# Fractional Fourier transforms as one plain float32 product instead of three rounded ones

**Trace summary.** How to read it: one execution, slowest core, us unless ns; L and a number is a source line. 1 busy time by engine, 2 the same in 40 slices (tenths; PEclk the granted TensorE clock), 3 DMA queues, 4 the chain that set the end, 5 groups by cost and what they waited for, 6 DMA issues and landing times. The chain is left out here.

```text
span 3940.5 us, 153302 instructions
## 1 busy us (share of the span) xinstructions
PE 3632.6 (92%) x52140; PEld 2392.3 (61%) x52140; DVE 3496.3 (89%) x8793; ACT 2801.6 (71%) x5882; POOL 1832.4 (47%) x1928
## 2 busy tenths in 40 slices
PE   3679999999999999999999999999999999999887
PEld 2556665666666566665666666566665666666544
DVE  4479998999989999998999989899998999989876
ACT  1377777777767777776777777677776777777774
POOL 1134454554535455454544545455453544545444
PEclk9999999999999999999999999999999999999999
DMA  4578786987869698796978879698786978867764
GB/s 138 170 215 236 208 258 187 262 222 231 244 189 261 181 262 240 209 256 176 267 212 239 243 200 263 179 264 225 227 252 178 264 201 245 241 188 222 198 168 121
DMA packets 798054, 860.76 MB, mean 218 GB/s; under 512 B 63590, under 2 KB 661300, under 8 KB 797172
## 3 DMA queue, kind: packets, MB, share of 16 engines
q1 hardware_dynamic: 797172, 849.82, 76.5%
HBM read 576.81 MB, written 272.76 MB: 216 GB/s over the span
## 5 line engine op out<-in xcount | busy, mean ns | idle before, releaser
L766 PE MATMUL bank<-tb,u 96*32 96x256 f32 x27648 | 1680.9, 388 | 42.9 <-DVE arena L1462 42.7
L1183 POOL TENSOR_TENSOR arena<-arena 32x512 f32<-32x512 f32 x512 | 669.9, 1308 | 1485.3 <-ACT arena L1000 1379.1
L766 PEld LDWEIGHTS bank<-tb,u 96*32 96x32 f32 x27648 | 859.9, 111 | 690.4 <-issue 127.8
L1034 ACT ACTIVATE dr<-bank,b0c 32x128 f32<-32x128 f32 x1024 | 367.9, 359 | 519.5 <-PE bank L735 507.5
L749 PE MATMUL bank<-arena,cur_freq 101*32 101x512 f32 x2048 | 544.4, 608 | 0.0
L746 PE MATMUL bank<-arena,cur_fft 128*32 128x512 f32 x1024 | 538.5, 608 | 0.0
L735 PE MATMUL bank<-arena,cur_w 128*32 128x128 f32 x12288 | 449.4, 280 | 92.3 <-ACT arena L991 42.5
L1142 POOL TENSOR_TENSOR arena<-arena 128x1024 f32<-128x1024 f32 (+1 forms) x193 | 475.3, 2463 | 66.8 <-issue 59.9
L735 PEld LDWEIGHTS bank<-arena,cur_w 128*32 128x32 f32 x12288 | 358.3, 112 | 211.8 <-ACT arena L991 88.9
L1537 DVE TENSOR_SCALAR dr<-bank,b0c 32x128 f32<-32x128 f32 x1024 | 358.3, 350 | 29.7 <-PE bank L735 6.0
L1490 DVE TENSOR_TENSOR arena<-dr 96x384 f32<-96x384 f32 (+1 forms) x513 | 384.7, 750 | 0.0
(11 more groups left out here) (168 smaller groups left out, 7659.8 us busy)
## 6 DMA issues: line engine op xcount, KB each, us to landing
planes<-arena SPq DMA_DIRECT2D x512, 320.0 KB, 4.3
stat_raw<-in_x SPq DMA_DIRECT2D x192, 512.0 KB, 5.0
arena<-planes SPq DMA_DIRECT2D x256, 384.0 KB
arena<-in_x SPq DMA_DIRECT2D x704, 128.0 KB, 4.2
arena<-in_x SPq DMA_DIRECT2D x176, 384.0 KB, 4.6
out<-arena SPq DMA_DIRECT2D x176, 384.0 KB, 3.9
arena<-in_x SPq DMA_DIRECT2D x256, 256.0 KB, 4.0
arena<-planes SPq DMA_DIRECT2D x256, 256.0 KB
```

The source lines that it names most:

```text
L766: last = mm(bank[j * G:(j + 1) * G, w * 2 * N:(w + 1) * 2 * N], u2[:, m, dw, third * G:(third + 1) * G], tb[:, g % 2, m, 2 * quarter:2 * q ...
L1034: op = act.activation(dr[0:G, k * ROWS + r, :], ps_c0[p, 0:N], ACT.Identity, bias=b0c[0:G, 0:1])
L1183: pool.tensor_tensor(sq[G:2 * G, 0, :], sq[G:2 * G, 0, :], sq[G:2 * G, 1, :], ALU.add).then_inc(sum_sb, 1)
```

**Old kernel.**

| | before |
|---|---|
| median of 3 runs | 3938.69 us (3928.72 to 3941.45) |
| profiled execution | 3942.29 us, span 3940.5 us |
| TensorE (PE) busy | 3632.6 us, 92% |
| TensorE weight loads (PEld) | 2392.3 us, 61% |
| VectorE (DVE) busy | 3496.3 us, 89% |
| ScalarE (ACT) busy | 2801.6 us, 71% |
| GpSimd (POOL) busy | 1832.4 us, 47% |
| mean granted TensorE clock | 0.974 |

**Reference program.**

```python
def _frft_mat(Np, alpha):              # one matrix per image; alpha comes from a small MLP
    Evec = jnp.asarray(_dis_s_np(Np), dtype=jnp.complex64)
    ...
    return Np ** 0.5 * jnp.einsum('ji,bj,jk->bik', Evec, phase, Evec)

def _frft2d(x, Fh, Fw):
    xc = jnp.fft.fftshift(x, axes=(2, 3)).astype(jnp.complex64)
    out = jnp.einsum('bij,bcjk->bcik', Fh, xc)
    out = jnp.einsum('bcij,bjk->bcik', out, Fw)
    return jnp.fft.fftshift(out, axes=(2, 3))

Fre = _frft2d(x_05, _frft_mat(H, alpha), _frft_mat(W, alpha))
Mix = jnp.concatenate([Fre.real, Fre.imag], axis=1)
Mix = _group_conv(Mix, conv05_w * Y, conv05_b, 0)
IFRFT = jnp.abs(_frft2d(Fre_out, ...-alpha...)) / (H * W)
out = jnp.concatenate([x_0, IFRFT, x_1], axis=1)
out = conv(out, conv2_w) + conv2_b
return x + out
```

**Change tried.** The split tiles go. The transform in multiplies the float32 image by a float32 matrix `gmat`, the transform out multiplies the float32 half-way result `tsb` by it, each as one product with float32 operands. GpSimd's split, VectorE's low parts of the half-way result and of the matrix, and the semaphores between them are gone; ScalarE makes the same copies as before, into float32 tiles.

```diff
-        ghi = sb("ghi", [N, 3, N], F32R)
-        glo = sb("glo", [N, 3, N], F32R)
-        xhi, xlo = sb("xhi", [N, N], F32R), sb("xlo", [N, N], F32R)
-        thi, tlo = sb("thi", [N, 2, N], F32R), sb("tlo", [N, 2, N], F32R)
+        gmat = sb("gmat", [N, 3, N])
+        tsb = sb("tsb", [N, 2, N])
...
             def transforms_in(m, c):
                 f = m * S + c
                 if c == 0:
-                    pe.wait_ge(gl_sb, done(m))
-                pe.wait_ge(xs_sb, done(f))
-                pe.wait_ge(tl_sb, before(f))
-                mm(ps_t[:, 0:2 * N], xhi[:, :], ghi[:, 1:3, :], start=True, stop=False)
-                mm(ps_t[:, 0:2 * N], xhi[:, :], glo[:, 1:3, :], start=False, stop=False)
-                mm(ps_t[:, 0:2 * N], xlo[:, :], ghi[:, 1:3, :], start=False, stop=True)\
-                    .then_inc(t_ps, 1)
+                    pe.wait_ge(g_sb, done(m))
+                pe.wait_ge(raw_in[pair_slot(c)], pair_use(m, c) * 32)
+                pe.wait_ge(t_sb, before(f))
+                mm(ps_t[:, 0:2 * N], raw[pair_slot(c)][:, 0, c % 2, :], gmat[:, 1:3, :],
+                   start=True, stop=True).then_inc(t_ps, 1)
...
-                pe.wait_ge(tl_sb, done(f))
+                pe.wait_ge(t_sb, done(f))
                 pe.wait_ge(y_sb, before(f))
                 for part in range(2):
-                    cut = slice(1 - part, 3 - part)
-                    mm(ps_y[:, 0:2 * N], thi[:, part, :], ghi[:, cut, :],
-                       start=(part == 0), stop=False)
-                    mm(ps_y[:, 0:2 * N], thi[:, part, :], glo[:, cut, :], start=False, stop=False)
-                    last = mm(ps_y[:, 0:2 * N], tlo[:, part, :], ghi[:, cut, :],
-                              start=False, stop=(part == 1))
+                    last = mm(ps_y[:, 0:2 * N], tsb[:, part, :], gmat[:, 1 - part:3 - part, :],
+                              start=(part == 0), stop=(part == 1))
                 last.then_inc(y_ps, 1)
...
             def copy_g(m):
                 act.wait_ge(g_ps, done(m))
-                act.activation(ghi[:, 1:3, :], ps_t[:, 0:2 * N], ACT.Copy)
-                act.activation(ghi[:, 0, :], ps_t[:, N:2 * N], ACT.Copy, scale=-1.0)\
-                   .then_inc(gh_sb, 1)
+                act.wait_ge(y_ps, done(m * S - 1))
+                act.activation(gmat[:, 1:3, :], ps_t[:, 0:2 * N], ACT.Copy)
+                act.activation(gmat[:, 0, :], ps_t[:, N:2 * N], ACT.Copy, scale=-1.0)\
+                   .then_inc(g_sb, 1)
...
-                def high_t(f):
+                def keep_t(f):
                     act.wait_ge(t_ps, done(f))
                     act.wait_ge(y_ps, before(f))
-                    act.activation(thi[:, :, :], ps_t[:, 0:2 * N], ACT.Copy).then_inc(th_sb, 1)
+                    act.activation(tsb[:, :, :], ps_t[:, 0:2 * N], ACT.Copy).then_inc(t_sb, 1)
...
-            def split(m, c):
-
-                f, image = m * S + c, raw[pair_slot(c)][:, 0, c % 2, :]
-                pool.wait_ge(raw_in[pair_slot(c)], pair_use(m, c) * 32)
-                pool.wait_ge(t_ps, before(f))
-                pool.wait_ge(xs_sb, before(f))
-                pool.sem_inc(turns, 1)
-                pool.tensor_copy(xhi[:, :], image).then_inc(xh_sb, 1)
-                pool.wait_ge(xh_sb, done(f))
-                pool.tensor_tensor(xlo[:, :], image, xhi[:, :].bitcast(F32),
-                                   ALU.subtract).then_inc(xs_sb, 1)
...
-            def low_g(m):
-                dve.wait_ge(gh_sb, done(m))
-                tt(glo[:, 1:3, :], ps_t[:, 0:2 * N].rearrange("p (a b) -> p a b", a=2),
-                   ghi[:, 1:3, :].bitcast(F32), ALU.subtract)
-                stt(glo[:, 0, :], ps_t[:, N:2 * N], -1.0, ghi[:, 0, :].bitcast(F32),
-                    ALU.mult, ALU.subtract).then_inc(gl_sb, 1)
...
-                def low_t(m, c):
-                    f = m * S + c
-                    dve.wait_ge(th_sb, done(f))
-                    tt(tlo[:, :, :], ps_t[:, 0:2 * N].rearrange("p (a b) -> p a b", a=2),
-                       thi[:, :, :].bitcast(F32), ALU.subtract).then_inc(tl_sb, 1)
```

More of the change, by code:

```diff
@@ L275, in build @@
         pl_out = sem("pl_out")
-        xs_sb, t_ps, th_sb, tl_sb = sem("xs_sb"), sem("t_ps"), sem("th_sb"), sem("tl_sb")
-        xh_sb = sem("xh_sb")
+        t_ps, t_sb = sem("t_ps"), sem("t_sb")
         ht_ps, ht_sb = sem("ht_ps"), sem("ht_sb")
@@ L288, in build @@
         tab_sb, el_sb, g_ps = sem("tab_sb"), sem("el_sb"), sem("g_ps")
-        gh_sb, gl_sb = sem("gh_sb"), sem("gl_sb")
+        g_sb = sem("g_sb")
         row_ps, row_sb, pl_ps, pl_sb = sem("row_ps"), sem("row_sb"), sem("pl_ps"), sem("pl_sb")
@@ L293, in build @@
         turns = sem("turns")
-        credits = [(s, 1) for s in (t_ps, th_sb, tl_sb, xs_sb, xh_sb, ht_ps, ht_sb, y_ps, y_sb,
+        credits = [(s, 1) for s in (t_ps, t_sb, ht_ps, ht_sb, y_ps, y_sb,
                                     h_ps, h_sb, x0_sb, c0_ps, c0_sb, mix_ps, sq_sb, sum_sb, abs_sb,
                                     fft_sb, c0a_sb, dif_sb, low_sb, c2_ps, e_sb, last_sb,
-                                    tab_sb, el_sb, g_ps, gh_sb, gl_sb, row_ps, row_sb,
+                                    tab_sb, el_sb, g_ps, g_sb, row_ps, row_sb,
                                     pl_ps, pl_sb, back_sb)]
@@ L787, in make_g @@
             def make_g(m):
-                pe.wait_ge(tl_sb, done(m * S - 1))
+                pe.wait_ge(t_sb, done(m * S - 1))
                 pe.wait_ge(el_sb, done(m))
@@ L1064, in step @@
                         if tin is not None and s < S - 2:
-                            high_t(tin[0] * S + tin[1])
+                            keep_t(tin[0] * S + tin[1])
                         if back:
@@ L1146, in sample @@
             def sample(n, front, back, follows=False, ahead=True):
-                ahead = ahead and front
                 def output_step(s, last=False):
@@ L1168, in after_output @@
                         pool.wait_ge(px_sb, summed(job) if what[0] is combine else stored(job))
[L1170 to L1174, removed]
                 def add_squares(s):
@@ L1178, in add_squares @@
                     after_output(s)
-                    after_split(s)
                     pool.wait_ge(sq_sb, done(b))
@@ L1184, in add_squares @@
                                        ALU.add).then_inc(sum_sb, 1)
[L1186 to L1191, removed]
                 def step(s, g, k):
-                    late = s == S - 2
                     if back:
                         add_squares(s)
-                    if not late:
-                        next_split(s, False)
                     what = output_step(s)
@@ L1201, in step @@
                         pool.wait_ge(sum_sb, done(n * S + s))
-                        after_split(s if late else s + 1)
                         what[0](n, what[1], what[2])
-                    if late:
-                        next_split(s, True)
                 strips(n, step)
-            split(0, 0)
-            sample(-1, True, False)
             sample(0, True, True)
@@ L1569, in step @@
                         planes(q)
[L1570 to L1573, removed]
                     if back:
@@ L1584, in step @@
                         transposed(*tin)
-                        low_t(*tin)
                     if front and s == 3:
@@ L1598, in _ @@
             scaled_vectors(0)
-            low_g(0)
             sample(-1, True, False)
```

**Outcome.** New time over old: 0.9903, so faster.

The changed kernel takes 3901.32 us (3898.02 to 3902.05, 4 runs) against 3939.70 us for the kernel before on the same chip: a ratio of 0.9903, 95% interval 0.9881 to 0.9925, so 1.0% faster. Its profiled execution took 3902.05 us, with a span of 3900.3 us and a mean granted TensorE clock of 0.987 (before 0.974).

What follows compares the result with a forecast made beforehand. TensorE, busy 92% of the span, was taken to bound the kernel, with VectorE at 89%. 3939 + 125 for plain products - 75 for waits = 3989 us; it predicted 3988 us, between 3935 and 4040.

Steps and rivals of the forecast that it cites:

- The price of the plain products: Transforms in and out: three plain products for nine rounded cost TensorE 0.26 us more per channel, +125 us over 480 channels.
- The relief: Work taken from VectorE and GpSimd: TensorE wins back 75 us of waiting, counted as 35, 20 and 20 us.
- TensorE recovers only what it waited for: VectorE is freed by about 200 us, but TensorE gains only from its recorded waits, 43.3 and 42.7 us.
- The two terms: The 125 us added for plain products and the 75 us taken off for waits, summed onto 3939 us.
- the wait for the low part: TensorE waiting for VectorE's low part, 43.3 us, mostly in the first 32 channels: 35 us counted as won.
- the folding: TensorE's wait for VectorE's folding, 42.7 us: 20 us counted as won.
- the chain that makes a matrix and the first channels' splits: Where an image's matrices are made and in the first channels' splits: a shorter chain wins 20 us.
- The splits on GpSimd are off the path: GpSimd's splits, taken away by the change, were held to be off the path; no size of their own.
- The strongest way to a faster kernel: VectorE paces most strips; lighter, it lets TensorE close nearly all idle time but 130 us: 3896 us; faster had chance 0.14.

**Why the prediction was wrong.**

It forecast 3988 us and slower (its sum says 3989: 125 us more for the plain products, 75 us less for what TensorE would no longer wait for); the kernel is faster, at 3901 us. In the changed kernel TensorE's idle time fell by 76 us (308 to 232), which is what the forecast had; its busy time rose by 36 us, where the forecast had 125. Point by point:

- **The price of the plain products, predicted 125 us: right, a little large, where nothing else holds TensorE up.** With the nine rounded products put back, and no splits, the kernel took 3794.6 us, by the ratios to the kernel before 113 us less than the changed one. A steady strip lasts 6.50 us in place of 6.27; the prediction had +0.26 us per channel, measured +0.23.
- **The relief, predicted 75 us: half of what stands against that full price, and this is the step that failed.** "TensorE recovers only what it waited for" was the sentence. Without the two splits, and with the same rounded products, the kernel is 151 us faster than before. TensorE's recorded idle time fell by 78 us (308 to 230), so the sum for idle time alone was near; but busy time of the very same 52140 instructions fell by 75 us too (3632.6 to 3557.3). The mean granted clock rose from 0.974 to 0.987, and where TensorE has work throughout, that is (1 - 0.974) x 3940.5 - (1 - 0.987) x 3787.6 = 53 us of the 75, an estimate from these rows; the other 22 us stay open. In the strip where an image's matrix is made, TensorE stood idle 2.18 us for VectorE, the clock fell to half, and the 48 instructions behind took 4.48 us, in place of 2.80 in the changed kernel. The Trainium skill ("Trainium Kernel Development and Optimization", section Performance Expectations) says that "matmul busy time (the `TensorMatrix` row) is a bad metric for how close a kernel is to roofline". It gives pipelining as the reason; the 75 us of busy time without work agree with the sentence, for another reason.
- **The two terms were added as if neither changed the other: wrong.** With the plain products alone, and both splits kept, the kernel took 3983.0 us, only 37 us more than before (ratio 1.0095), and taking the splits away from that one gives 76 us back (1.0095 against 0.9903), not 151: with the longer strips TensorE waited less even before the splits went (its idle time fell from 308 to 277 us). So 113 goes with 151, and 37 with 76, and both make the kernel 38 us faster. The forecast set the price of a kernel without waits against the relief of one with longer strips.
- **Which waits would go: in part.** It counted 35 us of the wait for the low part (43.3 us), 20 of the one for the folding (42.7), and 20, without a row, for the chain that makes a matrix and the first channels' splits. The folding was right (42.7 to 16.3 us). The wait for the low part was mostly replaced by one for ScalarE's copy, 25.3 us, so 18 us were won. The wait for the vectors of the matrix fell by 30 us (38.5 to 8.4), and the 18.6 us for the convolution's result in the strips of the statistics, which it left out, are all but gone. That the sum still came near the idle time is luck in part.
- **"The splits on GpSimd are off the path": wrong.** With the split alone put back into the changed kernel, 29 us of the gain are gone ((0.9977 - 0.9903) x 3942.7, give or take 12). It stands ahead of GpSimd's addition for the output and puts it off by 1.3 us in the strip of the group means; small instructions of VectorE, on which the next strip of TensorE waits, last until that addition ends. Two memsets in its place, nearly as long, which read nothing, brought most of that or all (ratio 0.9982); the split moved behind the addition took this wait away, and made another.
- **VectorE's low parts mattered, but not where the load was.** With them alone put back into the changed kernel, 31 us are gone (ratio 0.9981), and all of it in the first 32 channels, where TensorE waits for each: the first convolution starts at 213.5 us, not at 179.5, and 14 of these 34 us are busy time of the same instructions, at a granted clock of 0.91 in place of 1.00. In the middle of the run VectorE carried its low parts at no cost (3267.5 us for 14 images, 3269.3 without).
- **The strongest way to a faster kernel** was, in the prediction, that VectorE sets the pace of most strips, and that, with VectorE lighter, TensorE is busy 3633 + 133 us (133 is 0.26 us for all 512 channels) and idle for little but the 130 us of start and end: 3896 us. The time is near that by luck: TensorE is busy 3668 us and idle 232. Most strips were TensorE's, 6.27 us before as with no splits at all. VectorE was late in a few of the 32: against the kernel with rounded products and no splits, five of an image's strips were longer by 0.3 to 0.6 us, and those of the group means and of the matrix by 2.5 and 3.2 us.

So the main cause of the outcome: the plain products cost 113 us, and taking the two splits away gave 151 us back, because these had made TensorE wait in the first channels (29 us of it) and in a few strips of each image (123 us in 14 images; seven strips of the 32 hold nearly all of it), and the waits brought its clock down as well. How those 151 us part between the low parts and the split was not tried; the runs that part them have the plain products, with which the splits together cost 76 us.

**What to carry to other kernels.**

When work is taken from an engine that is not the busiest, look for the few places per round where the busiest engine waits for it, and price each with what follows: the wait, and the instructions at the lower clock behind it. A sum over recorded idle time misses the second, because it stands in the row as busy time. A price worked out for an engine that never waits does not simply add to a relief read from its waits: longer work on that engine hides some of them. And before a helper engine is called off the path, see what its instruction stands ahead of in its own queue.

**What the runs showed of the hardware.**

- An instruction of VectorE on three elements per partition lasted 1.96 to 2.28 us, to the end of a 2.37 us addition on GpSimd that it ran across. Additions of VectorE on 128 columns lasted 279 ns clear of GpSimd, and 455 and 427 ns on average in the kernel before. Memsets of GpSimd, which read nothing, stretched none: with two memsets a strip in place of the split, 1006 instructions of VectorE ran across a memset and no addition, and none lasted over 0.02 us longer than the shortest twentieth of its kind. The Trainium skill ("SBUF — State Buffer", section "SBUF: two separate sides") says the two engines share a pair of ports as an exclusive lock, which the one that starts first has for its whole instruction while the other is blocked; of VectorE's instructions it names those with two inputs in SBUF, against a GpSimd instruction that reads SBUF, and those in a mode that uses both its ports. The timelines agree: in one strip the addition ended at 1524.09 + 2.37 = 1526.46 us, and the small instruction at 1524.53 + 1.96 = 1526.49. Which of the two cases that instruction is, no run here shows.
- A product of 256 columns took TensorE 0.43 us with float32 operands (two in 0.86 us) and 0.118 us with rounded ones (eight in 0.94 us), about 3.7 times: three plain products, 1.29 us, cost more than nine rounded ones, 1.06 us.
